# A graph convolution on eight cores: when the gathers start, and in which order the last group is worked

## The chip, the cores and the metric

The kernel runs on all 8 cores of one Trainium2 chip. Every core works on its own 1024 rows of the result, and no core waits for another. A core has a matrix engine (TensorE, in the rows PE, its weight loads PEld), VectorE (DVE), ScalarE (ACT), GpSimd (POOL) and SyncE (SP), and 16 DMA engines that move data between HBM and its on-chip memory. The metric is the device time of the slowest core, in microseconds (us). The stated time is the median of the runs.

## What is computed

```python
def reference(x, adj, W, b):                     # x [8192, 128], adj [8192, 8192], W [128, 128], b [128]
    a_hat = adj + eye(8192)
    dinv = sum(a_hat, axis=1) ** (-0.5)
    a_norm = dinv[:, None] * a_hat * dinv[None, :]
    support = x @ W.T + b
    return layernorm(x + a_norm @ support, eps=1e-5)
```

All is float32. The adjacency is sparse in its values though it is stored dense: besides the diagonal, about one element in 4096 is not zero. A core needs a_hat's own 1024 rows, times the support of every node j that has an edge into them, scaled by dinv of j. And dinv of j is a sum over a whole row j of the adjacency, 8192 elements. So a core must know which of the other 7168 nodes touch its rows, and fetch their rows in full.

## The kernel before

**Two phases.** The first is a search. SyncE loads the core's rows of the adjacency, transposed (`own_t`, 7168 x 1024), as 56 tiles of 128 nodes, two tiles of 1 MB together to a batch, into a ring of four batches (`c_ring`, line 284); four more loads bring the core's own block. ScalarE takes the sum of absolute values of each tile (line 398) and counts it on the semaphore `found`; a node whose sum isn't zero touches this core. VectorE adds the tiles up (line 485) and TensorE counts columns (line 690), for the core's own degrees. After every 8 tiles, which are one window, VectorE and TensorE number the nodes found and write their row numbers into `row_at` (lines 441 to 479), a list whose slots stand 128 to a group; `at_ready` counts the windows listed. SyncE waits for all three engines before it fills a place of the ring again.

The second phase gathers. The nodes found make 13 groups of 128 (`GROUPS`). For a group g, GpSimd issues five indirect DMAs, which take their row numbers from `row_at`: one for the rows of `own_t` (line 335, 0.5 MB, ring `t_ring` of four groups), and four for x and the whole adjacency row, cut in four parts (line 346, 1.06 MB each, `a_ring` of three groups). Part 0 begins with the 128 elements of x. Which cores find how many nodes depends on the data, so the bytes differ a little from core to core.

**What is done with a group.** VectorE sums most of each of the four parts (`sum_part`, line 565) and ScalarE the rest (line 408). TensorE turns x (line 745), ScalarE copies the turned x out (`copy_x`, line 415), TensorE multiplies it by W (line 749), and VectorE adds the bias (`add_bias`, line 572). When all eight sums are there, VectorE adds them to the degree (`add_parts`, line 577), GpSimd raises it to -1/2 (line 353), and VectorE scales the support by it (`scale`, line 582). Then TensorE multiplies the group's `t_ring` rows by the support into the output banks (line 737): 8 products of 128 x 128.

**The order.** It is written out by hand on each engine; every engine works strictly in the order of its program and waits on semaphores. Up to group 10 TensorE makes the support of group g + 1 ahead of the product of group g; from group 11 on (`AT_ONCE`) the product comes first. In the end come two products of 512 columns that are used for nothing (`WARM`, line 785), the last group's product, bank by bank, and the layer norm of its four banks (lines 427 to 433 and 633 to 650), with 0.5 MB of stores. A first gather waits for list 5 (`FIRST_GATHER` 4, line 331); by then the lists of groups 0 to 7 are written. The functions that the change touches, and what calls them:

Of the kernel before, what the change touches and what calls it, by code (L numbers as in the profile page):

```python
# [37 lines left out]
BOUND = (1, 3, 4, 6, 8, 9)  # L38
GROUPS = 13
ALL_GROUPS = TILES  # L40
FIRST_GATHER = 4

OWN_LOAD = (8, 12, 16, 20)
OWN_ADD = (11, 15, 19, 23)
# [13 lines left out]
EPS = 1e-5  # L58
PAIRS = OT // 2
BANK = 512  # L60
WARM = 2

AT_ONCE = GROUPS - 2

# [1 line left out]
def build_program():  # L66
# [9 lines left out]
    with ExitStack() as ctx:  # L76
# [91 lines left out]
        found = sem("found")  # L168
# [94 lines left out]
        def window_of(g):  # L263
            return next(w for w in range(W) if g < closed(w))
# [38 lines left out]
        def _(pool):  # L303
# [24 lines left out]
            last_t = nc.gpsimd.to_reg(REST)  # L328

            def gather(g):  # L330
                pool.wait_ge(at_ready, max(window_of(g), FIRST_GATHER) + 1)
                if g >= TRING:
                    pool.wait_ge(multiplied, g - TRING + 1)

                nc.gpsimd.indirect_dma_start(  # L335
                    out=t_rows(g), out_offset=None, in_=own_t,
                    in_offset=bass.IndirectOffsetOnAxis(ap=row_at[:, g:g + 1], axis=0),
                    bounds_check=last_t, oob_is_err=False).then_inc(t_in[g % TRING], 16)
                for h in range(H):
                    if g >= GRING:  # L340

                        pool.wait_ge(v_summed, (g - GRING) * H + h + 1)
                        pool.wait_ge(a_summed, (g - GRING) * H + h + 1)
                        if h == 0:
                            pool.wait_ge(x_turned, g - GRING + 1)
                    nc.gpsimd.indirect_dma_start(  # L346
                        out=a_part(g, h), out_offset=None, in_=rest[h],
                        in_offset=bass.IndirectOffsetOnAxis(ap=row_at[:, g:g + 1], axis=0),
                        bounds_check=last_row, oob_is_err=False).then_inc(a_in[a_place(g, h)], 16)
# [41 lines left out]
        @block.scalar  # L391
        def _(act):
            for k in range(TILES):
                if k % B == 0:
                    act.wait_ge(*c_landed(k // B))
                if k >= 2:
                    act.wait_ge(found, k - 1)
                nc.scalar.activation(junk[:, k % 2], c_tile(k), ACT.Abs, accum_out=col_abs[:, k:k + 1])\  # L398
                  .then_inc(found, 1)
            act.wait_ge(found, TILES)  # L400
            for n in range(2):
                act.wait_ge(own_turned, n + 1)
                nc.scalar.copy(own_x_t[:, n * BANK:(n + 1) * BANK], ps_turn[:]).then_inc(own_copied, 1)

            def sum_part(g, h):
                act.wait_ge(*a_landed(g, h))
                share = a_part(g, h)[:, START[h] + V_COLS[h]:]
                nc.scalar.activation(share, share, ACT.Copy, accum_out=parts[:, g, H + h:H + h + 1])\  # L408
                  .then_inc(a_summed, 1)

            def copy_x(g):
                act.wait_ge(x_turned, g + 1)
                if g >= 1:
                    act.wait_ge(sup_done, g)
                nc.scalar.copy(x_t[:], ps_turn[:, 0:P]).then_inc(x_copied, 1)  # L415

            for g in range(GROUPS):
                sum_part(g, 0)
                sum_part(g, 1)
                copy_x(g)  # L420
                sum_part(g, 2)
                sum_part(g, 3)

            for q in range(0, PAIRS, 2):
                act.wait_ge(out_done, q + 1)
                for r in (2 * q, 2 * q + 1):
                    done = nc.scalar.activation(squares[:, q + r % 2], own_rows(r), ACT.Square, scale=F ** -0.5,
                                                accum_out=mean_var[:, r, 1:2])
                done.then_inc(squared, 1)
            for q in range(0, PAIRS, 2):  # L430
                act.wait_ge(rstd_ready, q + 1)
                for r in (2 * q, 2 * q + 1):
                    done = nc.scalar.activation(base[:, r], own_rows(r), ACT.Copy, scale=rstd[:, r:r + 1])
                done.then_inc(normed_a, 1)

        @block.vector
        def _(dve):
# [130 lines left out]
            def add_bias(g):  # L568
                dve.wait_ge(sup_done, g + 1)
                if g >= 2:  # L570
                    dve.wait_ge(multiplied, g - 1)
                nc.vector.tensor_tensor(support[:, g % 2], ps_sup[:, 0:F], bias[:], ALU.add).then_inc(sup_ready, 1)

            def add_parts(g):
                dve.wait_ge(v_summed, (g + 1) * H)
                dve.wait_ge(a_summed, (g + 1) * H)
                nc.vector.tensor_reduce(deg[:, g:g + 1], parts[:, g], AX_X, ALU.add).then_inc(deg_ready, 1)  # L577
# [34 lines left out]
            for g in range(GROUPS):  # L612
                if g > AT_ONCE:
                    scale(g - 1)
                sum_part(g, 0)
                sum_part(g, 1)
                if g == 0:
                    own_supports()
                    own_base()
                elif g <= AT_ONCE:  # L620
                    scale(g - 1)
                sum_part(g, 2)
                add_bias(g)
                if g == EXTRA_AT + 1:
                    extra_groups(dve, extra_group)
                sum_part(g, 3)
                add_parts(g)
            scale(GROUPS - 1)

            def bank_var(q):  # L630
# [32 lines left out]
        def _(pe):  # L663
# [74 lines left out]
                                            stop=last and r % 2 == 1)  # L738
                return done

            def make_support(g):
                pe.wait_ge(*a_landed(g, 0))
                if g >= 1:
                    pe.wait_ge(x_copied, g)
                nc.tensor.transpose(ps_turn[:, 0:P], a_part(g, 0)[:, 0:F], ident[:]).then_inc(x_turned, 1)  # L745
                pe.wait_ge(x_copied, g + 1)
                if g >= 1:
                    pe.wait_ge(sup_ready, g)
                nc.tensor.matmul(ps_sup[:, 0:F], x_t[:], w_t[:], start=True, stop=True).then_inc(sup_done, 1)  # L749
# [11 lines left out]


            pe.wait_ge(own_sup_ready, 2)
            make_support(0)
            pe.wait_ge(base_ready, 1)
            for q in range(PAIRS):
                nc.tensor.matmul(ps_out[:, q * BANK:q * BANK + 2 * F], ident[:], base[:, 2 * q:2 * q + 2],
                                 start=True, stop=False)
            for g in range(GROUPS - 1):
                if g < AT_ONCE:  # L770
                    make_support(g + 1)
                pe.wait_ge(s_ready, g + 1)
                pe.wait_ge(*t_landed(g))
                multiply(t_rows(g), support[:, g % 2], range(OT)).then_inc(multiplied, 1)
                if g < OT:
                    multiply(own_block[:, g], own_support[:, g], range(OT))
                if g == EXTRA_AT:
                    extra_groups(pe, extra_group)
                if g >= AT_ONCE:
                    make_support(g + 1)  # L780
# [31 lines left out]
```

## Time and profile before

| | us |
|---|---|
| Median of 3 runs (315.19 to 315.81) | 315.7 |
| The profiled execution, whole | 315.42 |
| Its slowest core, first to last instruction | 313.8 |
| Its other cores | 308.8 to 313.3 |

On the slowest core the engines are busy 54% (TensorE), 52% (VectorE), 42% (ScalarE) and 32% (GpSimd) of the span. The core's DMA engines move 95.03 MB at a mean of 303 GB/s; 34.74 MB of that is on the hardware queue (SyncE's loads) and 60.04 MB on the software queue (GpSimd's gathers). The chain of work that ended last is DMA in 70% of its length. Times in rows are us from the start of the core's own span; a row of the timeline gives the start, the length, the engine, the line and the operation, and in brackets how long the engine had been idle and what released it. "DMA share" is the mean busy share of the 16 DMA engines, counted at a packet's start, so that in a short stretch it can be over 1.

### The profile page before, as it was taken

To read this page: it belongs to the slowest core of one execution; us is meant where nothing else is said; L and a number is where in the kernel's file an instruction comes from. 1 tells how busy PE (TensorE), PEld (TensorE's weight loads), DVE (VectorE), ACT (ScalarE), POOL (GpSimd) and SP (SyncE) were. 2 spreads that over 40 slices of the span, in tenths; PEclk is the share of its full clock that TensorE was granted. 3 is DMA by queue.
4 is the path that set the end of the run, shared out by engine and by line. 5 is a ranking of instruction groups with operands and counts; after the bars stand their busy time and mean duration, and the time that the engine had idled before them with its cause. 6 is when DMAs were issued, how large, how long until landed. Compare 5 with 4: busy or idle time off the path is not lost.

```text
span 313.8 us, 3232 instructions; the slowest of 8 cores (308.8 to 313.8 us)
## 1 busy us (share of the span) xinstructions
PE 168.1 (54%) x862; PEld 157.7 (50%) x862; DVE 164.1 (52%) x237; ACT 130.8 (42%) x244; POOL 100.1 (32%) x109
## 2 busy tenths in 40 slices
PE   0451676969595998838163452628060823324480
PEld 0451676969595998726063451627060813314440
DVE  6651758987776995496334333324224333433641
ACT  0761555555555850463334333324143333433441
POOL 8940000000000388834533517071524244200012
PEclk9999999999999999968786958576877657575667
DMA  6999999999999999999999999999999999999602
GB/s 165 309 274 304 308 337 332 321 328 326 331 334 303 297 257 311 350 323 317 336 327 336 342 324 336 336 328 320 340 345 315 337 333 320 338 342 312 252 0 67
DMA packets 16919, 95.03 MB, mean 303 GB/s; under 512 B 1924, under 2 KB 4228, under 8 KB 6916
## 3 DMA queue, kind: packets, MB, share of 16 engines
q0 software_dynamic: 9360, 60.04, 57.9%
q1 hardware_dynamic: 7536, 34.74, 34.9%
q8 instruction: 9, 0.15, 0.2%
q14 instruction: 14, 0.11, 0.1%
HBM read 96.40 MB, written 0.52 MB: 309 GB/s over the span
## 4 chain that ended last, share of the span: by engine, by line
DMA 70%; issue 8%; POOL 7%; PE 7%; ACT 3%; DVE 2%; SPq 1%; POOLq 0%; DVEq 0%; ACTq 0%
DMA a_ring<-rest,row_at 44%; DMA c_ring<-own_t 25%; POOL a_ring L346 5%; PE ps_out L737 4%; ACT junk L398 2%; POOL t_ring L335 2%; PE ps_idx L685 1%; PE ps_turn L785 1%; PE ps_sup L749 1%; ACT a_ring L408 1%; ACT L398 0%; DVE parts L565 0%; POOLq L76 0%; SPq L290 0%; DVE stats L633 0%
## 5 line engine op out<-in xcount | busy, mean ns | idle before, releaser
L565 DVE TENSOR_REDUCE parts<-a_ring 128x1 f32<-128x960 f32 (+1 forms) x52 | 58.9, 1136 | 93.6 <-DMA a_ring<-rest,row_at 87.7
L408 ACT ACTIVATE a_ring<-a_ring 128x1120 f32<-128x1120 f32 (+1 forms) x52 | 58.3, 1122 | 99.5 <-DMA a_ring<-rest,row_at 99.4
L398 ACT ACTIVATE junk<-c_ring 128x1024 bf16<-128x1024 f32 x56 | 58.7, 1048 | 44.6 <-DMA c_ring<-own_t 44.6
L690 PE MATMUL ps_out<-one,c_ring 128*128 128x1 f32 x224 | 51.1, 351 | 32.3 <-DMA c_ring<-own_t 32.3
L690 PEld LDWEIGHTS ps_out<-one,c_ring 128*128 128x128 f32 x224 | 50.2, 330 | 33.2 <-issue 33.2
L485 DVE TENSOR_TENSOR own_sum<-own_sum,c_ring 128x1536 f32<-128x1536 f32 x28 | 49.1, 1754 | 28.2 <-DMA c_ring<-own_t 27.3
L335 POOL DMA_INDIRECT t_ring<-own_t,row_at x13 | 14.7, 1130 | 153.2 <-DVE row_at L479 88.0
L346 POOL DMA_INDIRECT a_ring<-rest,row_at x52 | 55.7, 1071 | 19.1 <-issue 14.6
L737 PE MATMUL ps_out<-support,t_ring 128*128 128x128 f32 x208 | 42.2, 388 | 4.6 <-DVE support L582 4.6
L737 PEld LDWEIGHTS ps_out<-support,t_ring 128*128 128x128 f32 x208 | 41.3, 303 | 6.2 <-issue 6.2
L749 PE MATMUL ps_sup<-w_t_sb,x_t 128*128 128x128 f32 x26 | 9.3, 459 | 44.6 <-ACT x_t L415 44.6
L749 PEld LDWEIGHTS ps_sup<-w_t_sb,x_t 128*128 128x128 f32 x26 | 6.1, 292 | 47.9 <-issue 47.9
L745 PE MATMUL ps_turn<-ident,a_ring 128*128 128x128 f32 x13 | 4.9, 376 | 42.1 <-DMA a_ring<-rest,row_at 35.2
L685 PE MATMUL ps_idx<-group_hot,own_support 128*128 128x56 f32 x112 | 25.4, 421 | 2.3 <-DVE group_hot L470 2.1
L685 PEld LDWEIGHTS ps_idx<-group_hot,own_support 128*128 128x128 f32 x112 | 24.5, 331 | 2.6 <-issue 2.5
L745 PEld LDWEIGHTS ps_turn<-ident,a_ring 128*128 128x128 f32 x13 | 2.2, 173 | 44.2 <-issue 44.1
L353 POOL TENSOR_TENSOR dinv<-deg,neg_half 128x1 f32<-128x1 f32 x13 | 7.4, 572 | 31.8 <-DVE deg L577 31.6
L737 PE MATMUL ps_out<-own_support,own_block 128*128 128x128 f32 x128 | 17.3, 294 | 0.0
L737 PEld LDWEIGHTS ps_out<-own_support,own_block 128*128 128x128 f32 x128 | 16.9, 213 | 0.0
L326 POOL MEMSET a_ring<- 128x2080 f32 x8 | 14.3, 1922 | 0.0
L398 ACT ACTIVATION_READ_ACCUMULATOR junk<-c_ring 128x1 f32 x56 | 10.4, 187 | 0.0
L408 ACT ACTIVATION_READ_ACCUMULATOR a_ring<-a_ring 128x1 f32 x52 | 9.7, 187 | 0.0
(87 smaller groups left out, 134.5 us busy)
## 6 DMA issues: line engine op xcount, KB each, us to landing
c_ring<-own_t SPq DMA_DIRECT2D x28, 1024.0 KB, 12.3
own_block<-own_cols SPq DMA_DIRECT2D x4, 1024.0 KB, 15.5
a_ring<-rest,row_at POOLq DMA_INDIRECT x52, 32.8
base<-x_own SPq DMA_DIRECT2D x1, 512.0 KB, 14.5
out<-base SPq DMA_DIRECT2D x4, 128.0 KB, 1.9
t_ring<-own_t,row_at POOLq DMA_INDIRECT x13, 30.2
w_t_sb<-w_t SPq DMA_DIRECT2D x1, 64.0 KB, 8.8
bias<-b SPq DMA_DIRECT2D x1, 64.0 KB, 10.2
```

Of the source, the lines that this page charges most:

```text
L326: nc.gpsimd.memset(a_ring[:, k], 0.0).then_inc(ring_zeroed, 1)
L335: nc.gpsimd.indirect_dma_start(out=t_rows(g), out_offset=None, in_=own_t, in_offset=bass.IndirectOffsetOnAxis(ap=row_at[:, g:g + 1], axis= ...
L346: nc.gpsimd.indirect_dma_start(out=a_part(g, h), out_offset=None, in_=rest[h], in_offset=bass.IndirectOffsetOnAxis(ap=row_at[:, g:g + 1], ...
L353: nc.gpsimd.tensor_tensor(dinv[:, g:g + 1], deg[:, g:g + 1], neg_half[:, 0:1], ALU.pow)\
L398: nc.scalar.activation(junk[:, k % 2], c_tile(k), ACT.Abs, accum_out=col_abs[:, k:k + 1])\
L408: nc.scalar.activation(share, share, ACT.Copy, accum_out=parts[:, g, H + h:H + h + 1])\
L485: nc.vector.tensor_tensor(own_sum[:], own_sum[:], tiles[:, :, 0:VC], ALU.add).then_inc(own_added, 1)
L565: nc.vector.tensor_reduce(parts[:, g, h:h + 1], a_part(g, h)[:, START[h]:START[h] + V_COLS[h]], AX_X, ALU.add)\
L685: done = nc.tensor.matmul(ps_idx, slot_hot[:, t], group_hot[:, t], start=t == 0, stop=t == WT - 1)
L690: done = nc.tensor.matmul(ps_own_deg[:, r:r + 1], tile[:, r * P:(r + 1) * P], one[:], start=False, stop=last and r == tiles[-1])
L737: done = nc.tensor.matmul(own_rows(r), columns[:, r * P:(r + 1) * P], s, start=False, stop=last and r % 2 == 1)
L749: nc.tensor.matmul(ps_sup[:, 0:F], x_t[:], w_t[:], start=True, stop=True).then_inc(sup_done, 1)
```

## The change

Three things are changed. The first gather on GpSimd waits for the list of its own window and, besides, for `found` to reach 52: ScalarE is then done with tile 52 of 56. All later gathers wait for the list of their own window alone. In the last group (12) TensorE turns x ahead of the product of group 11 (the function `make_support` is cut in two, and `turn_x` is called first), ScalarE copies it after the first of its four sums and not after the second, and VectorE adds the bias after all four sums and `add_parts`. And one of the two products of `WARM` is gone.

```diff
-FIRST_GATHER = 4
+FIRST_GATHER = 52
...
-WARM = 2
+WARM = 1
...
             def gather(g):
-                pool.wait_ge(at_ready, max(window_of(g), FIRST_GATHER) + 1)
+                pool.wait_ge(at_ready, window_of(g) + 1)
+                if g == 0:
+                    pool.wait_ge(found, FIRST_GATHER)
...
             for g in range(GROUPS):
                 sum_part(g, 0)
+                if g == GROUPS - 1:
+                    copy_x(g)
                 sum_part(g, 1)
-                copy_x(g)
+                if g < GROUPS - 1:
+                    copy_x(g)
...
                 sum_part(g, 2)
-                add_bias(g)
+                if g < GROUPS - 1:
+                    add_bias(g)
...
                 add_parts(g)
+            add_bias(GROUPS - 1)
             scale(GROUPS - 1)
...
-            def make_support(g):
+            def turn_x(g):
                 pe.wait_ge(*a_landed(g, 0))
                 if g >= 1:
                     pe.wait_ge(x_copied, g)
                 nc.tensor.transpose(ps_turn[:, 0:P], a_part(g, 0)[:, 0:F], ident[:]).then_inc(x_turned, 1)
+
+            def make_support(g):
                 pe.wait_ge(x_copied, g + 1)
...
             for g in range(GROUPS - 1):
+                turn_x(g + 1)
                 if g < AT_ONCE:
                     make_support(g + 1)
```

On GpSimd, at the start of the gathers, the row of the first gather and its waits. Before:

```order
L326 MEMSET a_ring 128x2080 x8
L335 DMA t_ring<-own_t,row_at 128x1024 [waits ring_zeroed,at_ready]
L346 DMA a_ring<-rest,row_at 128x2080 x4
L335 DMA t_ring<-own_t,row_at 128x1024 [waits at_ready]
L346 DMA a_ring<-rest,row_at 128x2080 x4
```

And after:

```order
L327 MEMSET a_ring 128x2080 x8
L338 DMA t_ring<-own_t,row_at 128x1024 [waits ring_zeroed,at_ready,found]
L349 DMA a_ring<-rest,row_at 128x2080 x4
L338 DMA t_ring<-own_t,row_at 128x1024 [waits at_ready]
L349 DMA a_ring<-rest,row_at 128x2080 x4
```

No instruction moved there; the first one has a wait more, and all that follows stands behind it.

On TensorE, at the end, the product of group 11 (t_in3), the turn of group 12 (a_in0) and what is made of it. Before:

```order
L737 MATMUL ps_out<-support,t_ring 128x128 [waits s_ready,t_in3]
L737 MATMUL ps_out<-support,t_ring 128x128 x7
L745 MATMUL ps_turn<-ident,a_ring 128x128 [waits a_in0,x_copied]
L749 MATMUL ps_sup<-w_t_sb,x_t 128x128 [waits x_copied,sup_ready]
L785 MATMUL ps_turn<-own_block,ident 128x512 [waits t_in0,a_in2]
L785 MATMUL ps_turn<-own_block,ident 128x512
L737 MATMUL ps_out<-support,t_ring 128x128 [waits s_ready]
```

And after:

```order
L753 MATMUL ps_turn<-ident,a_ring 128x128 [waits a_in0,x_copied]
L745 MATMUL ps_out<-support,t_ring 128x128 [waits s_ready,t_in3]
L745 MATMUL ps_out<-support,t_ring 128x128 x7
L759 MATMUL ps_sup<-w_t_sb,x_t 128x128 [waits x_copied,sup_ready]
L797 MATMUL ps_turn<-own_block,ident 128x512 [waits t_in0,a_in2]
L745 MATMUL ps_out<-support,t_ring 128x128 [waits s_ready]
```

The turn stands ahead of the 8 products of group 11 now, and of the two products of 512 columns one is left.

On VectorE, the last group's sums of parts 0 to 3 (a_in0 to a_in3). Before:

```order
L565 TENSOR_REDUCE parts<-a_ring 128x1 [waits a_in2]
L572 TENSOR_TENSOR support<-ps_sup,bias 128x128 [waits sup_done,multiplied]
L565 TENSOR_REDUCE parts<-a_ring 128x1 [waits a_in3]
L577 TENSOR_REDUCE deg<-parts 128x1 [waits v_summed,a_summed]
L582 TENSOR_SCALAR support<-support,dinv 128x128 [waits dinv_ready,sup_ready]
```

And after:

```order
L571 TENSOR_REDUCE parts<-a_ring 128x1 [waits a_in2]
L571 TENSOR_REDUCE parts<-a_ring 128x1 [waits a_in3]
L583 TENSOR_REDUCE deg<-parts 128x1 [waits v_summed,a_summed]
L578 TENSOR_TENSOR support<-ps_sup,bias 128x128 [waits sup_done,multiplied]
L588 TENSOR_SCALAR support<-support,dinv 128x128 [waits dinv_ready,sup_ready]
```

The addition of the bias, with its wait for TensorE, moved from between the third and the fourth sum to behind the degree.

## Rows read from the trace of the kernel before

**Rows 1.** Spans of the cores: span, mean granted clock.

```profile
core 1: 313.3 us, clock 0.820
core 3: 313.1 us, clock 0.834
core 7: 313.8 us, clock 0.826
```

**Rows 2.** Core 3, one stretch: us, busy of each engine (count), clock, DMA share, GB/s.

```profile
120.00:280.00 160.00, 76.01 (x392) 69.47 (x392) 65.12 (x96) 55.58 (x101) 67.32 (x70) 0.76 1.00 330
```

**Rows 3.** Core 3, timeline at the search's end: start us, us, engine, line, operation, [idle before].

```profile
106.06 0.17 DVE L479 CAST row_at<-row_sum 128x2 uint32<-128x2 f32 x1
...
107.18 1.89 POOL L335 DMA_INDIRECT t_ring<-own_t,row_at  x1 [88.36 <-DVE row_at L479]
...
109.95 1.76 DVE L485 TENSOR_TENSOR own_sum<-own_sum,c_ring 128x1536 f32<-128x1536 f32 x1
109.97 0.18 ACT L398 ACTIVATION_READ_ACCUMULATOR junk<-c_ring 128x1 f32 x1
110.42 1.06 ACT L398 ACTIVATE junk<-c_ring 128x1024 bf16<-128x1024 f32 x1 [0.27 <-DMA c_ring<-own_t]
110.99 1.59 POOL L346 DMA_INDIRECT a_ring<-rest,row_at  x1 [0.27 <-issue]
```

**Rows 4.** Core 3, DMA queues in 107 to 112.4: packets, MB, share of 16 engines.

```profile
q1 hardware_dynamic: 211, 1.57, 97.6%
```

**Rows 5.** The same in 112.4 to 114.4.

```profile
q0 software_dynamic: 103, 0.42, 71.8%
q1 hardware_dynamic: 35, 0.16, 25.8%
```

**Rows 6.** Core 6, timeline of GpSimd: the first gather.

```profile
103.94 1.89 POOL L335 DMA_INDIRECT t_ring<-own_t,row_at  x1 [85.10 <-DVE row_at L479]
```

**Rows 7.** Core 6, 105.4 to 109.2: DMA busy tenths in 40 slices, and the queues.

```profile
DMA  9449069690592078999998999004989270299969
...
q1 hardware_dynamic: 119, 0.88, 89.0%
```

**Rows 8.** Core 5, timeline of GpSimd: the first gather.

```profile
104.50 1.89 POOL L335 DMA_INDIRECT t_ring<-own_t,row_at  x1 [85.66 <-DVE row_at L479]
```

**Rows 9.** Core 5, DMA queues in 109.3 to 109.8.

```profile
q0 software_dynamic: 7, 0.03, 20.9%
```

**Rows 10.** Core 7, timeline of the end.

```profile
294.55 3.75 PE L737 MATMUL ps_out<-support,t_ring 128*128 128x128 f32 x16 [4.23 <-DVE support L582]
...
295.48 2.43 DVE L565 TENSOR_REDUCE parts<-a_ring 128x1 f32<-128x960 f32 x2 [0.18 <-DMA a_ring<-rest,row_at]
...
298.66 0.27 ACT L415 COPY x_t<-ps_turn 128x128 f32<-128x128 f32 x1 [1.97 <-PE ps_turn L745]
...
300.33 1.14 DVE L565 TENSOR_REDUCE parts<-a_ring 128x1 f32<-128x960 f32 x1
...
303.15 2.10 PE L737 MATMUL ps_out<-support,t_ring 128*128 128x128 f32 x16
```

**Rows 11.** Core 7, stretches of the end, as in Rows 2.

```profile
290.00:293.00 3.00, 0.32 (x3) 0.13 (x2) 1.40 (x4) 1.33 (x4) 0.00 (x0) 1.00 0.99 374
293.00:294.00 1.00, 0.00 (x0) 0.00 (x0) 0.15 (x1) 0.00 (x0) 0.54 (x1) 0.57 0.84 341
...
297.00:298.00 1.00, 1.00 (x7) 1.00 (x6) 0.91 (x1) 0.00 (x0) 0.00 (x0) 0.50 0.03 8
```

**Rows 12.** Core 3, timeline of the end.

```profile
299.69 1.15 DVE L565 TENSOR_REDUCE parts<-a_ring 128x1 f32<-128x960 f32 x1 [0.84 <-DMA a_ring<-rest,row_at]
...
302.48 2.02 PE L737 MATMUL ps_out<-support,t_ring 128*128 128x128 f32 x16 [1.17 <-DVE support L582]
```

**Rows 13.** Core 1, timeline of the end.

```profile
297.60 1.15 DVE L565 TENSOR_REDUCE parts<-a_ring 128x1 f32<-128x960 f32 x1 [0.43 <-DMA a_ring<-rest,row_at]
...
299.90 1.14 DVE L565 TENSOR_REDUCE parts<-a_ring 128x1 f32<-128x960 f32 x1
```

More of the change, by code:

```diff
@@ L763, in _ @@
             pe.wait_ge(own_sup_ready, 2)
+            turn_x(0)
             make_support(0)
```

## The prediction, made before the changed kernel was run

> **What bounds the kernel now.** I read the cores first: the metric is the slowest, and three stand close together, core 7 at 313.8, core 1 at 313.3, core 3 at 313.1 us [rows 1]. So a gain on core 7 counts only down to the next of them. Then the DMA share: on core 3 it is 1.00 over the 160 us from 120 to 280, at 330 GB/s [rows 2], and no engine is busy half of that time. The stream of loads is the bound; it is one chain, from the search's loads over to the gathers, and a microsecond in which the DMA engines have nothing is a microsecond at the end. Two places are left where order matters: the handover from search to gathers, near 113 us, and the tail after the last landing, about 15 us. The change touches both.
>
> **The handover.** On core 3 the list of window 4 is written at 106.23 (106.06 + 0.17) and GpSimd starts the first gather at 107.18, 0.95 later [rows 3]. No gather packet moves before 112.4: the hardware queue is alone, with 1.57 MB [rows 4]. In the next 2 us the gathers move 0.42 MB and the hardware queue its last 0.16 [rows 5]. I put the handover at 113.0. So there is hardly any overlap for the new wait to remove, and nothing is gained by starting later.
>
> What is lost? The new wait ends when ScalarE has done tile 52, the second of batch 25: 110.15 on core 3 (109.97 + 0.18). Plus the 0.95, the first gather is issued at 111.10 and not 107.18, 3.9 us later. All 15 indirect DMAs of groups 0 to 2 stand behind that wait on GpSimd, then own_dinv and the rest; nothing is queued on the DMA engines beyond batch 27. Whether they run dry depends on R, the time from the issue to the first gather packet, which the trace only bounds. Below: on core 6 the first gather was issued at 103.94 [rows 6], and seven of the fifteen slices from 105.4 to 106.8 stand at five tenths or less, while no software packet moved till 109.2 [rows 7]. Idle engines would have taken it, so R is over 2.5 us or so. Above: on core 5 it was issued at 104.50 [rows 8] and its packets are there in the stretch that ends at 109.8 [rows 9]: R is at most 5.3. In between, engines busy with batch 27 hide when it was ready. I take the middle, 3.9, as neither row is nearer.
>
> One thing shortens R. An indirect DMA that starts while VectorE runs an add ends 0.87 us after the add: the add at 109.95 ends at 111.71, the gather begun at 110.99 at 112.58 [rows 3]. The first one took 1.89 before; begun at 111.10 it too ends at 112.58, so it takes 1.48. That is 0.4 less, R is 3.5 (from 2.1 to 4.9), the first packet comes at 114.6 (113.2 to 116.0), and the DMA engines of core 3 stand still for 1.6 us (0.2 to 3.0). The same shift on the other cores is of that size, since their searches run to the same beat. Later stages don't give it back: the stream has no slack [rows 2]. Cost on core 3: 1.6 us.
>
> The trace's bound from below is at odds with a figure of the Trainium skill: DMA: Bandwidth & Descriptors, section Specifications, gives about 1 us to the first byte on the path of GpSimd's queue. By it the first packet would come at 112.1, ahead of the handover, and the sum would have no such cost; this is the case "no gap" below. The idle engines of core 6 speak against it [rows 6, 7].
>
> **The tail.** On core 7 the last part of x and adjacency has all but landed by 298, with 8 GB/s in the stretch 297 to 298 [rows 11], but VectorE sums it only at 300.33, since add_bias stands in front and waits for a product of copy_x's output, and copy_x runs at 298.66, behind group 11's product of 3.75 us [rows 10]. With x turned ahead of that product, copy_x between ScalarE's first two sums and add_bias behind the sums, VectorE goes from the third part (ends 297.91: 295.48 + 2.43) to the fourth, 2.4 us earlier. copy_x is one 0.27 on ScalarE, and pushes its sums: say 0.2 back. Gain on core 7: 2.2 us. add_bias (about 0.3) moves behind add_parts, where VectorE waits for GpSimd's power anyway; were that cover gone it would cost 0.3. The turn delays group 11's product by about 0.4, and by more where x lands later than the scale; the product ends near 299, and nothing needs it before the last one.
>
> On core 1 the same: third part done at 298.75 (297.60 + 1.15), fourth begun at 299.90 [rows 13]; the gain is between 0 and 1.15, by the landing, and I take 0.85. On core 3 the fourth part is summed the moment it lands, at 299.69, with a releaser DMA [rows 12]. Nothing in front of it can be shortened: gain 0.
>
> The second warming product goes. It sat in time in which PE waited for the scale, so it is worth nothing by itself, except on core 7, where the last product starts right behind it; that is in the 2.2.
>
> **Sum.** With the gap and the gain: core 7 313.8 - 2.2 + 1.5 = 313.1; core 1 313.3 - 0.85 + 1.8 = 314.3, its gap a little longer; core 3 313.1 + 1.6 = 314.7. The slowest was 313.8 and becomes 314.7: +0.9 us. The profiled execution took 315.42 us in all, 1.6 more than its span, and would take 316.3. The runs' median, 315.7, lies 0.3 above it; I count from that: 316.6 us. A measurement of this kernel tells about 0.2%, 0.6 us, from no change.
>
> **The rivals.**
>
> No gap. If R in the new place is under about 2 us, the gathers are ready when the search's loads end. Then core 3 stays at 313.1 and is the slowest: -0.7 us, 315.0, just faster. For it: the new issue falls near the end of VectorE's adds. Against: idle engines on core 6 without a gather packet for 2.5 us and more [rows 6, 7]. It decides at R = 1.9 on core 3. Chance 0.24.
>
> The whole gap. On core 3 the last engines went on from batch 26, which ScalarE takes up at 110.42 as it lands [rows 3], to batch 27, and not to the gather issued at 107.18; no gather packet in 107 to 112.4 [rows 4]. If an engine would have taken a gather that was ready there, it wasn't ready after 3 us, and R is nearer to 5.3: first packet 116.0, gap 3.0, 315.7 + 2.3 = 318.0. The Trainium skill, DMA: Bandwidth & Descriptors, section Queues, rings and completion order, states that each DMA engine goes round robin between the queues it has work for, packet by packet; by that rule this case holds, and the time is 317.4 to 318.0. Chance 0.20.
>
> The cold product. With one warming product, PE on core 3 ends it near 300 at the latest and stands until the last product at 302.48 [rows 12]. On core 7 the granted clock was 1.00 in the 3 us after a product and fell within 293 to 294 to a mean of 0.57 with PE idle since 290.3 [rows 11]. If it falls here, the last product takes 3.75 and not 2.10 us [rows 10], 1.7 more on top of the gap: 318.3. Against: the idle time is 2.5 us, less than what went by there. Chance 0.07.
>
> The change doesn't do what it says: if tile 52 were done before the list, the wait would be void. Here the list is at 106.23 and the tile at 110.15 [rows 3]; chance under 0.01.
>
> **How the numbers follow.** My forecast, a gap of 0.8 to 2.2 us, has a chance of 0.45 and its own range 315.8 to 317.2. It is slower by over 0.2% (from 316.3 on) in 0.30 of the 0.45 and within 0.2% in 0.15. The whole gap and the cold product add 0.27 to slower. No gap gives 315.0, on the border: 0.18 faster and 0.06 same. The rest, 0.04, goes to same. So faster 0.18, same 0.25, slower 0.57. The range goes from 315.0 (no gap) to 318.0 (whole gap), which are also the bounds of R.
>
> **What would show it.** A DMA share clearly under 1 in some 2 us near 113 to 115, with no software packet in it on any core, shows the gap; its length is R less 1.9 on core 3. If the first packet comes within 2 us of the issue, my R was wrong. In the tail, ScalarE's copy_x right behind its first sum of group 12 and VectorE's four sums in a row on core 7 show the gain; core 3's last sum must still be released by the DMA. If the slowest core is not 1 or 3, or its last landing did not move by the gap, the forecast is wrong.

## The result, and the profile after

| | before | after |
|---|---|---|
| Median | 315.75 us (315.19 to 316.38, 4 runs) | 319.02 us (318.52 to 319.88, 4 runs) |
| The profiled execution, whole | 315.42 | 319.88 |
| Its slowest core | 313.8 (core 7) | 318.3 (core 3) |

The medians lie 3.3 us apart. The ratio is 1.0089, with a 95% interval of 1.0055 to 1.0123, which is 2.8 us (1.7 to 3.9). I had said 0.9 us, and at most 2.3. The sign was right; the size was under a third of what came, and the median of 319.02 lies outside the range, which ended at 318.0.

The spans of the cores after, as in [rows 1]:

```profile
core 1: 318.1 us, clock 0.836
core 3: 318.3 us, clock 0.807
core 7: 311.4 us, clock 0.812
```

Core 7 came down by 2.4 us. Core 1 went up by 4.8 and core 3 by 5.2, and they end it in this execution. It is the longest of the four: in the others core 3 spans 315.8 to 317.6, and the slowest core of the four is 3 twice, 5 once and 6 once.

**The handover.** Core 3's timeline after, at the place of [rows 3] (start us, us, engine, line, operation):

```profile
108.56 0.19 ACT L401 ACTIVATION_READ_ACCUMULATOR junk<-c_ring 128x1 f32 x1
...
108.83 1.76 DVE L491 TENSOR_TENSOR own_sum<-own_sum,c_ring 128x1536 f32<-128x1536 f32 x1
...
109.70 1.98 POOL L338 DMA_INDIRECT t_ring<-own_t,row_at  x1 [90.87 <-ACT junk L401]
...
111.94 1.87 POOL L349 DMA_INDIRECT a_ring<-rest,row_at  x1 [0.27 <-issue]
```

The releaser is now ScalarE's tile, and the issue follows it by 0.95 us, as taken. This core's search ran 1.4 us earlier in this execution than in the one before. The DMA queues of core 3 after, in 109.7 to 112.3, and then in 112.3 to 114.3, as in [rows 4, 5]:

```profile
q1 hardware_dynamic: 88, 0.60, 69.0%
```

```profile
q0 software_dynamic: 118, 0.46, 82.0%
```

No gather packet moves in the 2.6 us after the issue, and then gathers move nearly alone. Over the eight cores the first gather packet comes 1.9 to 3.2 us after the issue (core 3: 2.67) and 0.9 to 3.5 us after the first DMA engine is through with the search (core 3: 1.4). So there is the hole, of about the forecast length. Core 3 microsecond by microsecond, before (start:end, length, busy us of PE, PEld, DVE, ACT and POOL with counts, clock, DMA share, GB/s):

```profile
112.00:113.00 1.00, 1.00 (x6) 1.00 (x6) 0.90 (x4) 0.61 (x2) 0.73 (x2) 1.00 1.01 332
113.00:114.00 1.00, 1.00 (x7) 1.00 (x6) 1.00 (x1) 0.00 (x0) 0.85 (x1) 1.00 1.02 279
114.00:115.00 1.00, 0.44 (x3) 0.39 (x3) 1.00 (x3) 0.25 (x1) 0.88 (x1) 1.00 0.95 305
```

and the same core after:

```profile
111.00:112.00 1.00, 1.00 (x6) 1.00 (x7) 0.90 (x4) 0.16 (x2) 0.73 (x2) 1.00 0.42 164
112.00:113.00 1.00, 1.00 (x6) 1.00 (x6) 1.00 (x2) 0.13 (x1) 1.00 (x1) 1.00 0.55 90
113.00:114.00 1.00, 0.49 (x4) 0.43 (x3) 1.00 (x2) 1.00 (x3) 0.81 (x1) 1.00 0.86 274
114.00:115.00 1.00, 1.00 (x6) 1.00 (x6) 1.00 (x1) 1.00 (x3) 0.92 (x1) 1.00 0.42 168
115.00:116.00 1.00, 1.00 (x7) 1.00 (x6) 0.90 (x2) 0.06 (x1) 1.00 (x1) 1.00 0.84 116
116.00:117.00 1.00, 1.00 (x7) 1.00 (x6) 1.00 (x1) 0.00 (x0) 0.73 (x2) 1.00 0.77 258
```

The last column shows what I had not thought of: behind the hole (111 to 113) comes a second dip (114 to 116). The first gather brings 0.5 MB, which the DMA engines move in about 1.6 us at 330 GB/s; GpSimd needs 2.2 us from one issue to the next (1.98 + 0.27, 111.94 less 109.70). Adding up what these six rows lack to 330 GB/s gives 0.91 MB, 2.8 us.

I did the same for each core of each profile: the megabytes moved in the 17 us that begin 3 us before the first DMA engine ends its part of the last search load, against 332 GB/s. The lost time, as a mean of the cores, is 1.3 us before and 3.9 us after. It counts a stretch in which the engines move slowly as well as one in which they stand still. This number, "lost DMA time", stands in the table of the experiments.

**The tail.** Core 7 after, at the place of [rows 10]:

```profile
294.46 3.74 PE L745 MATMUL ps_out<-support,t_ring 128*128 128x128 f32 x16
...
295.14 0.25 ACT L418 COPY x_t<-ps_turn 128x128 f32<-128x128 f32 x1
...
295.53 3.71 DVE L571 TENSOR_REDUCE parts<-a_ring 128x1 f32<-128x960 f32 x3 [0.38 <-DMA a_ring<-rest,row_at]
...
299.59 0.29 DVE L578 TENSOR_TENSOR support<-ps_sup,bias 128x128 f32<-128x128 f32 x1
299.72 0.54 POOL L356 TENSOR_TENSOR dinv<-deg,neg_half 128x1 f32<-128x1 f32 x1 [7.65 <-DVE deg L583]
...
300.87 2.02 PE L745 MATMUL ps_out<-support,t_ring 128*128 128x128 f32 x16 [0.54 <-DVE support L588]
```

copy_x runs behind ScalarE's first sum, VectorE's sums stand in a row (the last three are the one row of 3.71), and the bias is done while GpSimd takes the power. The last product begins at 300.87 and not 303.15: 2.3 us earlier. Core 3 after, at the place of [rows 12]:

```profile
301.48 1.10 PE L797 MATMUL ps_turn<-own_block,ident 128*128 128x512 f32 x2
...
303.63 1.15 DVE L571 TENSOR_REDUCE parts<-a_ring 128x1 f32<-128x960 f32 x1 [1.04 <-DMA a_ring<-rest,row_at]
...
306.42 3.75 PE L745 MATMUL ps_out<-support,t_ring 128*128 128x128 f32 x16 [3.84 <-DVE support L588]
```

The fourth sum still waits for the DMA, and begins 3.94 us later than the 299.69 of before. The last product starts 3.94 us later too, takes 3.75 us where it took 2.02 before, and from its start to the end of the span it is 11.86 us where it was 10.58: 1.3 more. 3.9 + 1.3 is the 5.2 us of core 3. The warming product ended at 302.58 and TensorE then did nothing for 3.84 us. Its clock on core 3 after (columns as above):

```profile
303.00:304.00 1.00, 0.00 (x0) 0.00 (x0) 0.36 (x1) 0.38 (x1) 0.00 (x0) 1.00 0.00 0
304.00:305.00 1.00, 0.00 (x0) 0.00 (x0) 0.83 (x2) 0.85 (x2) 0.00 (x0) 0.79 0.00 0
305.00:306.00 1.00, 0.00 (x0) 0.00 (x0) 0.43 (x3) 0.00 (x0) 0.54 (x1) 0.50 0.00 0
```

The granted clock fell from 1.00, the level of 2.4 GHz, to 0.50, that of 1.2 GHz, within this idle time. On core 1 the last product took 3.52 us; on the six other cores 2.02.

**The end of the stream.** The 3.94 us of core 3 are not all from the handover. Set against before, its 33rd megabyte moved 1.5 us earlier and its 40th 1.4 us later: 2.9 us were lost in between. The 90th came 1.0 us later, and the last gather's packets 4.0 us later. So the rest is from the last megabytes. DMA share and GB/s of core 3 before:

```profile
296.00:298.00 2.00, 1.34 (x7) 0.97 (x6) 0.95 (x2) 1.29 (x4) 0.00 (x0) 0.50 0.49 204
298.00:300.00 2.00, 2.00 (x4) 0.90 (x4) 1.16 (x3) 1.04 (x3) 0.00 (x0) 0.50 0.06 25
```

and after:

```profile
298.00:300.00 2.00, 2.00 (x11) 2.00 (x11) 0.90 (x2) 1.13 (x4) 0.00 (x0) 0.50 0.41 171
300.00:302.00 2.00, 1.98 (x10) 1.56 (x9) 0.95 (x2) 1.03 (x3) 0.00 (x0) 0.71 0.14 58
302.00:304.00 2.00, 0.58 (x2) 0.00 (x0) 0.96 (x2) 1.03 (x3) 0.00 (x0) 1.00 0.03 12
```

The stream doesn't stop at once: at the end it runs at a share of 0.03 to 0.14 (0.06 before), and the last landing comes some microseconds behind the bulk. How long this lasts differs between the two, by some 1 to 2 us, and I did not predict it.

### The profile page after: what moved, and what is told of

Same layout as the page of the kernel before. It is cut to its first block, busy times and chain, and to the rows that moved or that the text cites. A ratio compares the mean times of both kernels' runs of the same rounds, so it can differ in the third digit from the quotient of the medians.

```text
span 318.3 us, 3229 instructions; the slowest of 8 cores (310.8 to 318.3 us)
## 1 busy us (share of the span) xinstructions
PE 169.4 (53%) x860; PEld 160.1 (50%) x860; DVE 164.4 (52%) x237; ACT 131.0 (41%) x244; POOL 99.5 (31%) x109
## 4 chain that ended last, share of the span: by engine, by line
DMA 68%; PE 9%; issue 8%; DVE 6%; POOL 3%; ACT 2%; SPq 1%; POOLq 1%; DVEq 0%; ACTq 0%
DMA a_ring<-rest,row_at 44%; DMA c_ring<-own_t 24%; PE ps_idx L693 3%; PE ps_out L745 3%; POOL a_ring L349 2%; DVE a_ring L510 2%; PE ps_out L698 2%; DVE own_sum L491 2%; ACT a_ring L411 1%; ACT junk L401 1%; DVE group_hot L476 1%; POOL t_ring L338 1%; PE ps_sup L759 0%; DVE group_hot L468 0%; POOLq L77 0%
## 5 line engine op out<-in xcount | busy, mean ns | idle before, releaser
L745 PE MATMUL ps_out<-support,t_ring 128*128 128x128 f32 x208 | 44.6, 404 | 4.1 <-DVE support L588 4.1
L745 PEld LDWEIGHTS ps_out<-support,t_ring 128*128 128x128 f32 x208 | 43.4, 317 | 5.1 <-issue 5.1
L745 PE MATMUL ps_out<-own_support,own_block 128*128 128x128 f32 x128 | 18.1, 302 | 0.0
L745 PEld LDWEIGHTS ps_out<-own_support,own_block 128*128 128x128 f32 x128 | 17.9, 223 | 0.0
```

Of the source, the lines that this page charges most:

```text
L745: done = nc.tensor.matmul(own_rows(r), columns[:, r * P:(r + 1) * P], s, start=False, stop=last and r % 2 == 1)
```

## The experiments

After the traces I had these theories: A, the later first gather and its lost DMA time; B, the slow last product; C, that this product is slow only since the landings are late; D, that every microsecond of later issue costs, hole or not; E, that also the handover of before loses a little. The second dip is a part of A. All comparisons are with the kernel before on the same chip; 5 to 12 runs of each kernel and 21 to 25 of before stand behind a ratio, and 4 and 4 behind that of the changed kernel. "Mean of the cores" is the mean span of all eight cores over these runs, less that of before. The last column is from one profile of each kernel.

| run | wait of first gather | tail | warming | ratio (95%) | mean of the cores | lost DMA time |
|---|---|---|---|---|---|---|
| before | list 5 | old | 2 | 1 | 0 | 1.3 us |
| after | tile 52 | new | 1 | 1.0089 (1.0055 to 1.0123) | | 3.9 |
| e1 | tile 52 | old | 2 | 1.0112 (1.0067 to 1.0158) | +3.0 us | 3.8 |
| e2 | list 5 | new | 1 | 0.9991 (0.9966 to 1.0015) | -1.0 | 1.0 |
| e3 | tile 52 | new | 2 | 1.0095 (1.0057 to 1.0134) | +2.3 | 3.9 |
| e4 | list 5 | new | 2 | 0.9980 (0.9953 to 1.0007) | -1.3 | 1.0 |
| e5 | tile 50 | old | 2 | 1.0046 (1.0019 to 1.0072) | +0.6 | 1.8 |
| e6 | tile 54 | old | 2 | 1.0220 (1.0190 to 1.0250) | +5.7 | 7.0 |
| e7 | tile 52, small gather last | old | 2 | 1.0085 (1.0054 to 1.0117) | +2.2 | 3.3 |
| e8 | list 4 | new | 2 | 0.9968 (0.9938 to 0.9999) | -2.2 | -0.1 |
| e9 | as e1 | | | 1.0101 (1.0071 to 1.0130) | +3.2 | 3.9 |
| e10 | as e7 | | | 1.0074 (1.0046 to 1.0103) | +2.1 | 2.9 |
| e11 | as e8 | | | 0.9962 (0.9935 to 0.9989) | -1.7 | -0.3 |
| e12 | list 4 | old | 2 | 0.9985 (0.9963 to 1.0007) | -0.3 | -0.3 |

### The three parts apart: e1 to e4

e1, the kernel before with the new wait alone:

```diff
-FIRST_GATHER = 4
+FIRST_GATHER = 52
...
-                pool.wait_ge(at_ready, max(window_of(g), FIRST_GATHER) + 1)
+                pool.wait_ge(at_ready, window_of(g) + 1)
+                if g == 0:
+                    pool.wait_ge(found, FIRST_GATHER)
```

> The kernel before, with one thing changed: the first gather waits for tile 52. Tail and two warming products as before. Theory A (the later first gather is what costs, since the DMA engines run dry behind the search): the last landings come about as late as in the changed kernel, 3 to 4 us behind those of before, and as the last product keeps its 2.0 us, the time is 315.75 + 2.5 to 3.5 = 318.3 to 319.2. Theory B (the last product on cores 1 and 3, which takes 3.5 to 3.75 us, is most of the loss, and the gap is what I predicted, 1.6 us): 315.75 + 1.6 = 317.3.

It came out 1.1% slower, at the upper end of what theory A said. The wait alone costs 3.5 us (2.1 to 4.9), as much as the whole change, and theory B falls as the main cause: the slow last product is no large part of the time.

e2, the changed kernel with the old wait put back, and one warming product:

```diff
-FIRST_GATHER = 52
+FIRST_GATHER = 4
...
-                pool.wait_ge(at_ready, window_of(g) + 1)
-                if g == 0:
-                    pool.wait_ge(found, FIRST_GATHER)
+                pool.wait_ge(at_ready, max(window_of(g), FIRST_GATHER) + 1)
```

> The changed kernel with the old wait of the first gather (list 5): tail in the new order, one warming product. Theory A: no hole at the handover, last landings as before; what is left of the change is the gain on core 7 and the slow last product on the cores that wait for their last landing: core 3 313.1 + 1.3 to 1.7 = 314.6, so 316.4 to 316.8, +0.2 to +0.3%. Theory C (the slow last product is a thing of the late landings and will not come with the old start): core 3 stays at 313.1, core 7 comes down by 2: 315.0 to 315.2.

Theory A's 316.4 us would be a ratio of 1.002, theory C's 315.1 one of 0.998. The measured 0.9991 lies between them, and its interval holds the second and ends just under the first. What speaks on the product itself is the trace. Core 3 of e2, the end:

```profile
293.81 1.29 PE L795 MATMUL ps_turn<-own_block,ident 128*128 128x512 f32 x2
298.73 3.75 PE L743 MATMUL ps_out<-support,t_ring 128*128 128x128 f32 x16 [3.62 <-DVE support L586]
```

The last product is slow here too (3.65 us on core 1, behind 2.74 us of idle TensorE), with the gathers started early: theory C is wrong.

e3, the changed kernel with the second warming product back:

```diff
-WARM = 1
+WARM = 2
```

> The changed kernel with two warming products and not one. On core 3 PE then ends its warming 1.1 to 2.2 us later and is idle for 1.6 to 2.7 us before the last product, not 3.84. If the idle time is what makes the last product slow, it goes back to 2.0 us on cores 1 and 3 and the time from 319.0 to 317.4. If it makes no difference, because even so PE is idle too long, the time stays at 319.0.

Core 3 of e3, the end:

```profile
297.20 1.96 PE L797 MATMUL ps_turn<-own_block,ident 128*128 128x512 f32 x4
302.14 2.02 PE L745 MATMUL ps_out<-support,t_ring 128*128 128x128 f32 x16 [2.98 <-DVE support L588]
```

With TensorE idle for 2.98 us and not 3.84 on core 3, and for 0.53 and not 2.66 on core 1, the last product is quick again on both (2.02 us). But the time isn't: 1.0095, where 317.4 us would have been 1.005. In the runs' time the slow product is worth less than they can tell.

e4, the tail's new order alone, which is e2 with two warming products:

```diff
-WARM = 1
+WARM = 2
```

> The tail's new order alone: the wait of the first gather and the two warming products as before. If the order gives what I predicted, core 7 comes down to 311.6, core 1 to 312.5 and core 3 stays at 313.1, all with a last product of 2.0 us: 315.0 to 315.2, 0.2% faster. If the order itself opens the pause of PE ahead of the last product (group 11's product and the support are done earlier), the last product is slow on core 3 also with two warming products: 316.4 to 316.8, as with one.

It is 0.2% faster, as expected, though the interval (-0.5 to +0.1%) holds no change too. The mean spans show it better than the slowest core does: core 7 from 309.3 to 308.1, core 1 from 310.1 to 309.2, core 3 from 310.7 to 310.6. Core 3 of e4:

```profile
299.89 2.02 PE L743 MATMUL ps_out<-support,t_ring 128*128 128x128 f32 x16 [2.47 <-DVE support L586]
```

The order itself doesn't slow the last product. Between e4 and e2, which ran on the same chip and differ by the one warming product, lie 0.1%, or 0.6 us in the mean of the slowest core (310.8 against 311.4): the best measure of what the second warming product is worth, with intervals that overlap.

### When the first gather starts: e5, e6

Both are e1 with another number, 50 in e5 and 54 in e6:

```diff
-FIRST_GATHER = 52
+FIRST_GATHER = 50
```

> The kernel before with the first gather waiting for tile 50, one batch earlier than the changed kernel's 52; tail and warming as before. On core 3 of before's profile tile 50 is done at 107.70, so the issue is at 108.7, 1.5 us later than with list 5 and about 4 us ahead of the handover. Theory A (it costs only what the DMA engines run dry, and the first packets follow the issue by 1.9 to 3.2 us): no hole, same time as before or up to 0.3% slower. Theory D (every microsecond of later issue costs, since fewer gathers lie queued when the hardware queue ends): 1.5 of 3.9 us later, so 0.4 of what tile 52 costs, +0.45%.

It is 0.46% slower, as theory D gives; the interval (0.19 to 0.72%) excludes no cost, and its lower part is what A allowed. The rows of core 3 of e5, GpSimd's first issue, the DMA queues in 108.4 to 112.3, and the stretches that follow:

```profile
108.41 2.29 POOL L337 DMA_INDIRECT t_ring<-own_t,row_at  x1 [89.58 <-ACT junk L400]
```

```profile
q1 hardware_dynamic: 126, 1.00, 93.7%
```

```profile
113.00:114.00 1.00, 1.00 (x6) 1.00 (x5) 1.00 (x2) 0.04 (x1) 0.73 (x2) 1.00 1.08 295
114.00:115.00 1.00, 0.44 (x3) 0.39 (x3) 1.00 (x2) 1.00 (x2) 1.00 (x1) 1.00 1.10 230
115.00:116.00 1.00, 1.00 (x7) 1.00 (x6) 1.00 (x1) 1.00 (x4) 0.73 (x2) 1.00 0.86 250
```

There is no hole: the first gather packet came in the very microsecond in which the search's loads ended (on five cores their times agree to 0.01 us, on the others within 0.4). Still the stream runs at 230 to 295 GB/s for some microseconds, where before it ran at 279 to 332. So a cost sets in before the DMA engines run dry, and my rule "no gap, no cost" doesn't hold. Why is not shown. I take it that little is queued behind a first gather that is issued late, but in two of these rows the DMA share is over 1: there the engines are busy and move less.

> The same with the wait for tile 54, one batch later than 52, about 2.3 us. Where the DMA engines already run dry each further microsecond of wait must be one of time: +2.3 us on top of the 1.1% of the wait for tile 52 alone, so 1.9% slower than before (1.6 to 2.2%). If instead the loss at tile 52 comes from something that a later wait does not deepen (VectorE's adds slowing the issue, or contention with the last search loads), it stays at 1.1%.

1.022, at the upper end of what was expected. Against the 1.0112 and 1.0101 of tile 52, the later batch costs another 3.4 to 3.8 us of the time and 2.4 to 2.7 us of the mean of the cores, for some 2.3 us of wait. Core 3 of e6:

```profile
113.00:114.00 1.00, 0.74 (x4) 0.65 (x4) 1.00 (x3) 0.79 (x1) 0.56 (x1) 1.00 0.00 0
114.00:115.00 1.00, 0.75 (x4) 0.78 (x4) 1.00 (x1) 1.00 (x3) 1.00 (x1) 1.00 0.00 0
115.00:116.00 1.00, 1.00 (x7) 1.00 (x6) 0.90 (x2) 0.40 (x2) 0.73 (x2) 1.00 0.25 45
...
118.00:119.00 1.00, 1.00 (x7) 1.00 (x6) 0.90 (x5) 0.00 (x0) 0.73 (x2) 1.00 0.21 17
```

The hole is 3 us wide. The second dip, at 118, stands 2 us behind the first gather packet (115.78), as in the changed kernel (112.37, and the dip from 114 on).

### The second dip: e7, e9, e10

e7 is e1 with group 0's gather of own_t's rows behind its four others; e9 is e1 again, and e10 is e7 again:

```diff
-                nc.gpsimd.indirect_dma_start(out=t_rows(g), ...)
+                def gather_t():
+                    nc.gpsimd.indirect_dma_start(out=t_rows(g), ...)
+                if g:
+                    gather_t()
                 for h in range(H):
...
+                if g == 0:
+                    gather_t()
```

> The kernel before with the wait for tile 52 alone and, in group 0 only, the 0.5 MB gather of own_t's rows behind the four of 1.06 MB instead of ahead of them. After the late start the traces show a second dip: the first gather's 0.5 MB are moved in 1.5 us while GpSimd needs 2.1 us to issue the next. If this second dip is a part of the loss, a first gather of 1.06 MB covers it and the time comes down by 0.6 to 1.0 us against the wait for tile 52 alone: +0.8% against before rather than +1.1%. If the loss is the first hole alone, it stays at +1.1%.

> The kernel before with the wait for tile 52 alone once more, as the partner of the next run on the same chip: +1.1% (0.7 to 1.6%) against before, and a DMA time lost near the handover that is 2.5 us more than before's on the mean of the cores.

> The wait for tile 52, with group 0's gather of 0.5 MB behind its four of 1.06 MB, once more beside its partner, since the first time they ran on different chips (+0.85% and +1.12%, with intervals that overlap). If the second dip is a part of the loss: 0.6 to 1.0 us less than its partner. If not: the same as its partner within 0.3 us.

Both times, e7 against e1 on different chips and e10 against e9 on the same one, the kernel with the large gathers first is 0.27% (0.85 us) ahead in the ratio, and 0.8 and 1.1 us in the mean of the cores. On core 3 the stretches from 113 to 115, of e9:

```profile
113.00:114.00 1.00, 1.00 (x7) 1.00 (x6) 0.90 (x2) 0.37 (x2) 1.00 (x1) 1.00 0.58 83
114.00:115.00 1.00, 1.00 (x7) 1.00 (x6) 1.00 (x1) 0.00 (x0) 0.73 (x2) 1.00 0.54 141
```

and of e10:

```profile
113.00:114.00 1.00, 1.00 (x6) 1.00 (x6) 1.00 (x1) 0.00 (x0) 0.73 (x2) 1.00 1.09 416
114.00:115.00 1.00, 1.00 (x7) 1.00 (x7) 0.72 (x1) 0.00 (x0) 1.00 (x1) 1.00 0.96 383
```

The dip is gone on this core (core 7 of e10 still moves only 75 and 100 GB/s in the two microseconds behind its hole). So the second dip is real and worth about 0.9 us, of the 2.6 us of lost DMA time that the late start adds. The intervals of the two ratios overlap in each pair; it is the agreement of the two pairs, and the rows, that I go by. One more thing shows here: in e9, with the old tail and two warming products, the last product took 3.25 us on core 1 after 2.65 us of idle TensorE, and 2.91 on core 3 after 2.98, where e3's took 2.02 after 2.98. With the 2.66 us of core 1 in the changed kernel and the 2.74 in e2, the slow products come behind 2.65 to 3.84 us of idle TensorE and quick ones behind up to 2.98. The idle time alone, then, doesn't decide whether it is slow. In e9 the clock was still granted in full (1.00) when the product began, and fell to 0.50 while it ran.

### An earlier start: e8, e11, e12

e8 and e11 are the same kernel, e4 with this line; e12 is the kernel before with this line alone:

```diff
-FIRST_GATHER = 4
+FIRST_GATHER = 3
```

> The tail's new order with two warming products and a first gather that starts EARLIER than before: at list 4 (90.2 us on core 3 of before's profile) and not list 5 (106.2). Theory A (before has a lead of 5 us already and no hole): the gathers issued in that time go beside the search's loads or behind them, the bytes are the same: as the tail's order alone, -0.2%. Theory E (also before loses a little at the handover, its rate up to 130 us is 318 to 327 GB/s and not 332): up to 0.5 us more, -0.35%. Against: the gathers take DMA time from the search's loads, the numbering of rows comes later, and with it the later lists: +0.3% or more.

> Tail order, two warming products, first gather at list 4, once more for a surer interval: -0.3% against before (-0.6 to 0). Its search now ends at 127 to 132 us with the gathers running beside it since 93 to 97.

> The kernel before with the first gather at list 4 and nothing else. The dose from the other side: if the handover of before itself loses about 1 us of DMA time on each core (a 17 us stretch around it moves 1.3 us less than at 332 GB/s), which overlap takes away, the cores' mean comes down by 0.9 us and the slowest by 0.5 to 0.9: -0.15 to -0.3%. If before's lead of 5 us is already enough: 0.0%. If the search's own chain (its numbering and lists come later when it shares the DMA engines) costs: above +0.2%.

e8 and e11 are 0.32 and 0.38% faster than before: the only version here that beats both kernels, each time with an interval that lies below 1. The DMA queues of core 3 of e11 in 95 to 110, while search and gathers run side by side:

```profile
q0 software_dynamic: 393, 2.51, 50.0%
q1 hardware_dynamic: 365, 2.62, 50.0%
```

Search loads and gathers share the engines half and half. The Trainium skill (DMA: Bandwidth & Descriptors, section Queues, rings and completion order) has each engine go round between its queues packet by packet; this row agrees, 50.0% against 50.0%, once the gathers have begun; before that they had stood behind the search's loads for 5.5 us. And the handover has no dip any more, in core 3 of e11, 108 to 130:

```profile
108.00:118.00 10.00, 3.16 (x24) 3.00 (x23) 3.20 (x5) 2.85 (x5) 4.53 (x3) 1.00 1.01 338
118.00:130.00 12.00, 7.83 (x37) 7.63 (x37) 6.95 (x10) 5.03 (x11) 0.00 (x0) 1.00 1.00 333
```

The lost DMA time goes from 1.3 us to nothing. But e12, the earlier start alone, gains only 0.15% and 0.3 us in the mean of the cores. So less lost DMA time was not less time here: 1.6 us against 0.3. Part of the rest is given back in the last megabytes, where, as shown above, few engines are busy: core 3 of e12,

```profile
290.00:292.00 2.00, 1.89 (x9) 1.49 (x8) 1.05 (x1) 1.06 (x2) 0.00 (x0) 0.50 0.54 225
292.00:294.00 2.00, 1.43 (x3) 1.00 (x4) 0.97 (x2) 1.20 (x4) 0.00 (x0) 0.50 0.14 58
294.00:296.00 2.00, 2.00 (x4) 0.67 (x2) 1.18 (x3) 1.06 (x3) 0.00 (x0) 0.50 0.02 8
```

Its bulk is done by 291 and its last gather still lands after 294. In the means of the cores, e12 has moved 90 MB at 276.8 us and lands its last at 293.5; e4, on another chip, 277.7 and 293.4. Why some DMA engines lag at the end, and more so after an early start, stays open; I made no run on it.

## Why the prediction was wrong, step by step

**What bounds the kernel: right.** In e1, e5, e6 and e9 the mean of the cores followed the lost DMA time: 2.5, 0.5, 5.7 and 2.6 us more lost, 3.0, 0.6, 5.7 and 3.2 us longer. Later stages did not give a late start back, as the prediction had it. It doesn't hold the other way round: an early start alone (e12) lost 1.6 us less and gained 0.3.

**The issue: right in time, not in length.** It came 0.95 us behind tile 52. I had the first one take 1.48 us; it took 1.98 on core 3, and 1.21 to 2.07 on the others. The 0.87 us from VectorE's add to the end of the issue, which I had read from a gather of `a_ring`, is 1.08 for the first gather on all four cores where such an add was running at its start (core 3: 108.83 + 1.76 + 1.08, or about 111.68).

**R, the time to the first gather packet: too long, though within its bounds on core 3.** I took 3.5 (2.1 to 4.9); it was 2.67 on core 3 and 1.9 to 3.2 over the cores. The term that was too large is the one behind the issue's end. I had 2.0 us there (3.5 less 1.48). Where the engines ran dry it was 0.7 us in most cases: 0.68 to 0.77 on 35 of the 40 cores of after, e1, e3, e6 and e9 (core 3 after: 0.70, up to 2.0 on one). The upper bound, 5.3 us from core 5 [rows 8, 9], was one of busy engines and said nothing of idle ones: when the search's loads keep the engines busy the first packet takes 5.0 to 5.8 us (e8, e11, e12, every core). R isn't one number. A figure of about 1 us to the first byte, which I had quoted from the Trainium skill (DMA: Bandwidth & Descriptors, Specifications), is not what the traces show from the start of the issue, as I had used it: the shortest of all cores and runs is 1.9. From the issue's end, 0.7 us is near it.

**The gap: right in size, by luck.** 1.6 us forecast for core 3, 1.4 found. R was 0.8 us shorter than I took it, and the first DMA engine was through with the search 1.3 us after the issue, where I had 1.9. The two errors nearly cancel.

**What failed is the step from the gap to the cost:** "the DMA engines of core 3 stand still for 1.6 us ... Cost on core 3: 1.6 us". It takes for granted that behind the first packet the stream is at once at 330 GB/s. It isn't: there is a second dip, since GpSimd issues a gather every 2.2 us in that stretch, and the first one is only 0.5 MB. Before, five microseconds of lead let the queue fill while the search still ran. Measured, the new wait adds 2.5 us of lost DMA time on core 3 and 2.6 in the mean of the cores, and 3.0 to 3.2 us of span. About 0.9 us of that is the second dip (e7, e10). Why the span grows by some 0.5 us more than the lost DMA time stays open. With 3.1 us in place of 1.6 the prediction's own sum gives 313.1 + 3.1 = 316.2 for core 3, 2.4 us above the 313.8 of before, where the ratio says 2.8 (1.7 to 3.9). The same step made the rival "no gap", with its condition R = 1.9, wrong: e5 had no hole and still lost 0.46%.

**The whole gap** (318.0) came nearest in its number but not in its way: its first packet at 116.0 was not there, with R at 2.67. Its premise was that an engine busy with the search would have taken a gather that was ready. It didn't: on core 3 of before, 0.7 us behind the issue's end is 109.8, and the first gather packet came at 112.5. On six of that kernel's eight cores it came within 0.05 us of the moment at which the first DMA engine was through with the search, and e5 shows the same. In that stretch the round robin that the prediction cites from the Trainium skill is not what the traces show.

**The tail: right for core 3 and core 1, too large for core 7.** Over the runs of e4: core 3 gained 0.1 us (0 forecast), core 1 0.9 (0.85), core 7 1.2 (2.2). In the one profile after, core 7's last product starts 2.3 us earlier although the gathers began later, and its span is 2.4 shorter where I had 0.7. That VectorE sums four parts in a row, and that the bias hides behind the power, is in the rows.

**The cold product: its chance was far too low.** I gave it 0.07, and it is in both profiles of the new tail with one warming product, on both of the cores that wait longest for their last landing. The step that failed is "the second warming product ... sat in time in which PE waited for the scale, so it is worth nothing by itself". The time that I had for the idle TensorE on core 3, 2.5 us, was too small: it was 3.84, since the warming product began as the third part landed, 2.2 us ahead of the fourth, and took only 1.10 us. The price on core 3, 1.7 us, was right for the product and 1.3 for the span. In the runs' time it is worth 0.1% or so, by e2 and e4, with intervals that overlap, and e3 could not tell it.

**The sum.** Forecast: gap +1.6 to 1.8 and gains on the other cores, +0.9. Measured in ratios: the wait +1.0 to 1.1% (e1, e9), the tail -0.2% (e4), one warming product less +0.1% (e2 against e4), together +0.9 to 1.0%, against +0.89% for the whole. The parts add up, but each of the last two is within what its interval can tell from nothing. The forecast said that the slowest core would be 1 or 3, and that it would be wrong otherwise. It held in the profiled execution and one other; in the remaining two it was 5 and 6.

## What to carry to other kernels

Where a queue takes over a stream from another, count not only whether its first packet is in time but how many microseconds of data it has queued by then, against the time that its engine needs from one issue to the next; put the large transfer first where the lead is short. An earlier start is cheap where the queues share fairly: it takes nothing from the total and covers the handover. Work that only keeps TensorE's clock up has to end close to the product it serves on the core that waits longest, so look for it there and not on the core that is slowest today.

## What was unexpected of the hardware

The time from GpSimd's issue to the first packet of an indirect gather was 1.9 to 3.6 us where the engines ran dry, most of it the issue itself (1.2 to 2.7 us, the longer where VectorE was running a large add; in the changed kernel it then ended 1.08 us behind the add). It was 5.0 to 5.8 us where another queue kept the engines busy; in that time 1.7 to 2.0 MB of the other queue's loads went by. After that both queues moved at 50.0% of the engines' time each. And the last megabytes of the stream take several microseconds at a DMA share of 0.02 to 0.14.
